# The hand-over from a gated delta-rule chain to expert tiles in another order, with 21 tiles in the first part

### What does this kernel compute?

```python
def step(S, inp):                       # over the 512 tokens of a sequence
    k_t, q_t, v_t, beta_t, a_t = inp
    S = S * a_t[..., None, None]
    kv_mem = jnp.einsum('bhd,bhde->bhe', k_t, S)
    delta = (v_t - kv_mem) * beta_t
    S = S + k_t[..., :, None] * delta[..., None, :]
    y_t = jnp.einsum('bhd,bhde->bhe', q_t, S)
    return (S, y_t)
...
ctx = _rmsnorm(ys, norm_w) * jax.nn.silu(gate)
attn = ctx @ Wo.T + bo
...
x = _layernorm(x + attn)
routing_indices = jnp.argmax(x @ router_w.T, axis=-1)
for e in range(8):                      # xe: the tokens of expert e
    ye = (silu(xe @ gate_w[e].T) * (xe @ up_w[e].T)) @ down_w[e].T
...
x = _layernorm(x + ye)
```

### What was edited?

The first part of the expert tiles covers seven windows of sorts, which makes it 21 tiles. In the last block TensorE runs 20 repeats of a product of 512 columns (the result is written over later), the last state copy stands ahead of the turned copy on ScalarE, and the router of that window moves into the hand-over, behind the delta sums. There the two late chunks of the output come behind the delta sums, two more repeats follow, the expert steps stand in other places, and the second table (`table_b`) starts inside the last routing. SyncE loads the first weights ahead of the wait for the sorts and issues the fill ahead of the last four weight loads of the first part. In the expert tiles the roots are taken over larger groups, the norms start at tile step 22 (before at step 14), the squares stand ahead of the silu from tile step 21 on, and the last four tiles' roots (three groups) are taken on ScalarE by logarithm and exponential.

```diff
-WA = 6
+WA = 7
...
         NR, NX, NV, NG, NH, NO = 32, 4, 24, 6, 3, 12
-        PE_TAIL, ACT_TAIL, DVE_TAIL = 6, 4, 6
...
         def finish_sync(eng):
 
-            fill_regions(eng)
-            for tile in range(TA, TA + NG - 1):
+            for tile in range(TA, TA + 4):
                 load_weights(eng, tile)
             eng.wait_ge(s_sorted, 16 * (NT - WA * TW))
             eng.wait_ge(s_pad, 16 * (1 + E))
             for tile in range(TA, TA + NG):
                 load_rows(eng, tile)
+            load_weights(eng, TA + NG - 2)
             for tile in range(TA, NF):
                 if tile + NG < NF:
                     load_rows(eng, tile + NG)
...
-            tile = step - 1
-            if 0 <= tile < NF:
-                after(eng, s_sum, tile)
-                after(eng, s_var, tile - 2)
-                A(res2_sq[tile % 2][:, :], res2[tile % NV][:, :], ACT.Square, scale=D ** -0.5,
-                  accum_out=var2[:, tile:tile + 1]).then_inc(s_var, 1)
+            def squares():
+                tile = step - 1
+                if 0 <= tile < NF:
+                    after(eng, s_sum, tile)
+                    after(eng, s_var, tile - 2)
+                    A(res2_sq[tile % 2][:, :], res2[tile % NV][:, :], ACT.Square, scale=D ** -0.5,
+                      accum_out=var2[:, tile:tile + 1]).then_inc(s_var, 1)
+
+            if step >= TA:
+                squares()
             tile = step + 2
             if 0 <= tile < NF:
                 after(eng, s_gate, tile)
                 after(eng, s_hid, tile - 2)
                 A(silu[tile % 2][:, :], g_ps(tile)[:, 0:IC * P], ACT.Silu).then_inc(s_silu, 1)
-
-        roots = [0] + list(range(TA - 4, NF - 3, 3)) + [NF - 2, NF - 1, NF]
+            if step < TA:
+                squares()
+
+        roots = [0, TA - 4, TA + 6, TA + 14, TA + 21, TA + 27] + list(range(TA + 31, NF - 3, 3))
+        ROOTS_POOL = len(roots) - 1
+        roots += [NF - 2, NF - 1, NF]
+        NORM = TA + 1
         root_of = {tile: n for n in range(len(roots) - 1) for tile in range(roots[n], roots[n + 1])}
 
...
-            if step < TA - 3:
+            if step < NORM:
                 return 0
-            done = max(n for n in range(len(roots)) if roots[n] <= max(step - 2, TA - 4)) if step < NF + 3 else -1
-            return min(roots[done], 8 + (4 * (step - (TA - 3)) + 2) // 3)
+            done = max(n for n in range(len(roots)) if roots[n] <= (step if n > ROOTS_POOL else step - 2))
+            return min(roots[done], 8 + (7 * (step - NORM) + 2) // 5)
...
-            for step in range(ACT_TAIL, NF + 4):
-                if step == TA - 3:
+            def last_root(n):
+                first, last = roots[n], roots[n + 1]
+                after(eng, s_var, last - 1)
+                nc.scalar.activation(rstd2[:, first:last], var2[:, first:last], ACT.Ln).then_inc(s_log, 1)
+                after(eng, s_log, n - ROOTS_POOL)
+                nc.scalar.activation(rstd2[:, first:last], rstd2[:, first:last], ACT.Exp, scale=-0.5).then_inc(s_rstd_last, 1)
+
+            for step in range(ACT_TAIL, NF + 1):
+                if step == NORM:
                     for tile in range(normed(step)):
                         norm(tile)
                 expert_act(eng, step)
-                if step > TA - 3:
+                if step == NF - 3:
+                    nc.scalar.preload_act_table_set("natural_log_exp_and_others")
+                for n in range(ROOTS_POOL, len(roots) - 1):
+                    if step == roots[n + 1]:
+                        last_root(n)
+                if step > NORM:
                     for tile in range(normed(step - 1), normed(step)):
                         norm(tile)
-            assert normed(NF + 3) == NF
...
             sent = 0
-            for n in range(len(roots) - 1):
+            for n in range(ROOTS_POOL):
                 a, b = roots[n], roots[n + 1]
                 after(eng, s_var, b - 1)
                 nc.gpsimd.tensor_tensor(rstd2[:, a:b], var2[:, a:b], minus_half[:, :].to_broadcast([P, b - a]), ALU.pow) \
                     .then_inc(s_rstd, 1)
-                until = min(a if n else 4, 4 * (n + 1))
+                until = b - 3 if n > 5 else b - 5
                 for tile in range(sent, until):
                     scatter(tile)
                 sent = max(sent, until)
...
             for n, step in enumerate(range(DVE_TAIL, NF + 1)):
-                if n < 3:
-                    table_b(eng, 6 * n, 6 * n + 6)
                 expert_dve(eng, step)
+                if n < 4:
+                    table_b(eng, (7, 9, 13, 15)[n], (9, 13, 15, n_table_b)[n])
...
+            def keep_busy(n, times):
+
+                def go():
+                    for _ in range(times):
+                        i = mm(y_ps[0], ident[:, :], w_proj[:, 0:4, :], start=True, stop=True, skip_group_check=True)
+                    return i
+                b.step(f"warm{n}", w, go)
...
                 y_chunks(w, 0)
+                b.wait(dve, "y_n7", p)
+
+                keep_busy(0, 8)
                 attention(p)
                 late_chunks("y1", 4, 6)
-                late_chunks("y1_6", 6, 7)
+                keep_busy(1, 4)
                 turn(p)
-                router(p)
+                keep_busy(2, 8)
                 return
 
             if b.tail:
-                late_chunks("y1_7", 7, 8)
                 b.wait(dve, "y_prod3", p)
-                y_deltas()
+                y_deltas("y_near")
+                late_chunks("y", 6, 8)
+                router(o)
+                keep_busy(3, 2)
                 y_sums(p, post_ps[:, 0:2 * T])
                 if not b.dry:
                     b.wait(act, "d_keep7", p)
@@ -860,23 +903,25 @@
                 residual(p)
                 if not b.dry:
                     expert_pe(b.eng, -1)
+                count(NW - 3)
+                if not b.dry:
                     expert_pe(b.eng, 0)
-                attention(p)
-                if not b.dry:
-                    expert_pe(b.eng, 1)
-                count(NW - 3)
-                if not b.dry:
-                    expert_pe(b.eng, 2)
-                turn(p)
-                if not b.dry:
-                    expert_pe(b.eng, 3)
                 b.wait(dve, "before", NW - 3)
                 b.wait(dve, "ends", NW - 3)
                 count(NW - 2)
+                if not b.dry:
+                    expert_pe(b.eng, 1)
+                attention(p)
+                if not b.dry:
+                    expert_pe(b.eng, 2)
+                    expert_pe(b.eng, 3)
+                    expert_pe(b.eng, 4)
+                turn(p)
+                if not b.dry:
+                    expert_pe(b.eng, 5)
                 router(p)
                 if not b.dry:
-                    expert_pe(b.eng, 4)
-                    expert_pe(b.eng, 5)
+                    expert_pe(b.eng, 6)
                 b.wait(dve, "before", NW - 2)
                 b.wait(dve, "ends", NW - 2)
                 count(NW - 1)
...
                 keep(NCH * w + 6)
+                keep(NCH * w + 7)
                 x1_turned(p)
-                keep(NCH * w + 7)
-                router_logits(p)
                 return
 
             if b.tail:
                 y_square()
+                router_logits(o)
                 y_root()
                 if not b.dry:
                     nc.scalar.preload_act_table_set("silu_and_others")
-                    for step in range(-3, 1):
+                    for step in range(-3, 2):
                         expert_act(b.eng, step)
                 variance(p)
                 b.step("ln_ln", p, lambda: A(rstd[:, :], var[:, :], ACT.Copy, bias=LN_EPS, scale=1.0 / D))
                 if not b.dry:
-                    expert_act(b.eng, 1)
+                    expert_act(b.eng, 2)
+                    expert_act(b.eng, 3)
                 x1(p)
                 if not b.dry:
-                    expert_act(b.eng, 2)
+                    expert_act(b.eng, 4)
                 x1_turned(p)
                 if not b.dry:
-                    expert_act(b.eng, 3)
+                    expert_act(b.eng, 5)
...
                 q_times_s(w, 2)
-                sort_to(w0 + 4, w0 + 6)
+                sort_to(w0 + 4, w0 + 7)
                 q_times_s(w, 3)
-                sort_to(w0 + 6, w0 + 8)
+                sort_to(w0 + 7, w0 + 10)
                 q_times_s(w, 4)
-                sort_to(w0 + 8, w0 + 10)
+                sort_to(w0 + 10, w0 + 12)
                 context(p)
                 q_times_s(w, 5)
-                sort_to(w0 + 10, w0 + 12)
+                sort_to(w0 + 12, w0 + 15)
                 q_times_s(w, 6)
-                sort_to(w0 + 12, w0 + 13)
...
-                w0 = SORTED[w - 1] + 13
+                w0 = SORTED[w - 1] + 15
...
-                sort_to(w0 + 10, w0 + 14)
+                sort_to(w0 + 10, w0 + 13)
                 b.wait(act, "ln_ln", p)
```

(93 more changed lines are left out.)

### What does the profiler show before the change?

How to read it: one execution, slowest core, us unless ns; L and a number is a source line. 1 busy time by engine, 2 the same in 40 slices (tenths; PEclk the granted TensorE clock), 3 DMA queues, 4 the chain that set the end, 5 groups by cost and what they waited for, 6 DMA issues and landing times.

```text
span 816.5 us, 13705 instructions
## 1 busy us (share of the span) xinstructions
PE 685.7 (84%) x3545; PEld 511.5 (63%) x3545; DVE 606.4 (74%) x1554; ACT 410.9 (50%) x1281; POOL 653.6 (80%) x800
## 2 busy tenths in 40 slices
PE   8779798898998989999999895876685877899990
PEld 3446465574755757657566574665574767889990
DVE  3899999999999999999999999997521512233330
ACT  6636555566555565565655652332121345455560
POOL 2889999999999999999999999985566155655564
PEclk9879899999999999999999997897695989999995
DMA  6823234232442334323342332173452355556630
GB/s 170 214 64 94 81 104 120 78 94 85 116 110 81 85 94 118 108 81 94 98 129 72 85 77 69 49 252 99 147 159 78 114 200 191 201 196 223 214 110 11
DMA packets 135917, 97.27 MB, mean 119 GB/s; under 512 B 95630, under 2 KB 110225, under 8 KB 135714
## 3 DMA queue, kind: packets, MB, share of 16 engines
q1 hardware_dynamic: 130514, 87.55, 36.2%
q0 software_dynamic: 4320, 8.43, 3.2%
q10 hardware_dynamic: 1008, 0.43, 0.2%
HBM read 39.80 MB, written 31.43 MB: 87 GB/s over the span
## 4 chain that ended last, share of the span: by engine, by line
DVE 42%; PE 24%; POOL 13%; issue 7%; another core or an unknown queue 4%; ACT 4%; DMA 2%; SPq 2%; DVEq 0%; ACTq 0%; POOLq 0%
PE banks L432 9%; DVE banks L1817 8%; DVE upd L1805 7%; DVE banks L1791 6%; DVE prod L1775 5%; PE banks L654 4%; DVE banks L1801 4%; DVE mix L1795 4%; PE banks L445 4%; POOL q_prod L1255 4%; DVE upd L1786 3%; POOL u L1255 2%; POOL solve L1255 2%; PE banks L424 1%
## 5 line engine op out<-in xcount | busy, mean ns | idle before, releaser
L1255 POOL TENSOR_TENSOR q_prod<-s_keep,q_gam 128x512 f32<-128x512 f32 x128 | 139.9, 1097 | 12.8 <-ACT s_keep L965 12.2
L707 PE MATMUL banks<-q_prod,ident 128*128 128x256 f32 x496 | 118.8, 394 | 22.0 <-POOL q_prod L1255 22.0
L542 DVE TENSOR_TENSOR hid<-banks,silu 128x384 f32<-128x384 f32 x71 | 39.6, 558 | 127.4 <-issue 48.9
L432 PE MATMUL banks<-xs_t,w_tile 128*128 128x128 f32 x852 | 114.7, 285 | 19.2 <-ACT xs_t L462 9.7
L965 ACT ACTIVATE s_keep<-banks 128x128 f32<-128x128 f32 x128 | 49.8, 389 | 159.6 <-DVE upd L1805 155.8
L707 PEld LDWEIGHTS banks<-q_prod,ident 128*128 128x128 f32 x496 | 95.6, 197 | 46.4 <-POOL q_prod L1255 33.1
L432 PEld LDWEIGHTS banks<-xs_t,w_tile 128*128 128x128 f32 x852 | 105.8, 199 | 25.4 <-ACT xs_t L462 13.4
L1817 DVE TENSOR_REDUCE banks<-upd 128x128 f32<-128x640 f32 x127 | 105.2, 828 | 7.6 <-ACT z_s L1194 0.5
L1791 DVE TENSOR_REDUCE banks<-prod 128x64 f32<-128x576 f32 x128 | 93.8, 733 | 0.0
L1775 DVE TENSOR_TENSOR prod<-banks,k_gam 128x512 f32<-128x512 f32 x128 | 88.4, 690 | 2.9
L654 PE MATMUL banks<-kkqk,ident 128*128 128x320 f32 (+2 forms) x272 | 82.5, 462 | 8.7 <-ACT y_rms L993 5.0
(11 more groups left out here) (214 smaller groups left out, 1470.2 us busy)
## 6 DMA issues: line engine op xcount, KB each, us to landing
w_tile<-gate_up_we SPq DMA_DIRECT2D x71, 352.0 KB
xs<-x_sorted SPq DMA_DIRECT2D x71, 64.5 KB, 2.4
x_ct<-in_x_ct SPq DMA_DIRECT2D x16, 256.0 KB, 3.2
k_dram<-kq_s SPq DMA_DIRECT2D x16, 256.0 KB, 2.9
q_dram<-kq_s SPq DMA_DIRECT2D x16, 256.0 KB, 3.7
out<-v_s SPq DMA_DIRECT2D x16, 256.0 KB, 2.7
out<-beta SPq DMA_DIRECT2D x16, 256.0 KB, 2.6
k_h<-k_dram SPq DMA_DIRECT2D x16, 256.0 KB, 3.0
```

The lines of the kernel that those rows point to most:

```text
L432: last = mm(ps(tile)[:, c * P:(c + 1) * P], w_tile[tile % NG][:, g * I + c * P:g * I + (c + 1) * P], xs_t[tile % NX][:, :], start=True, st ...
L707: i = mm(out, ident[:, :], q_prod[m][:, :, d, :], start=(m == 0 and d == 0), stop=(d == DH - 1), skip_group_check=True)
L1255: b.step(label, win, lambda: tt(out, x, y, op))
```

### How long did it take before?

| | |
|---|---|
| time, median of 3 (lowest to highest) | 822.77 us (820.98 to 825.48) |
| the profiled execution: time, span | 818.27 us, 816.5 us |
| mean granted TensorE clock | 0.918 of full speed |
| busy: TensorE, VectorE, GpSimd, ScalarE | 685.7, 606.4, 653.6, 410.9 us |
| chain of waits: VectorE, TensorE, GpSimd, issue | 42%, 24%, 13%, 7% |

### Faster or slower?

Slower: a run takes 2.3% more time than it did.

| | before | changed |
|---|---|---|
| time, median of 10 (lowest to highest) | 821.22 us (818.89 to 825.48) | 839.58 us (837.51 to 845.79) |
| ratio to before, 95% interval | | 1.0231 (1.0202 to 1.026) |
| the profiled execution: time, span | 818.27 us, 816.5 us | 836.93 us, 834.9 us |
| busy: TensorE, VectorE, GpSimd, ScalarE | 685.7, 606.4, 653.6, 410.9 us | 702.1, 607.9, 647.8, 413.4 us |
| chain of waits: "another core or an unknown queue" | 4% | 6% |

The account below looks back on a forecast made before the run. TensorE was taken to pace the expert tiles but mostly to wait for others in the hand-over. The terms 10 + 6 + 2 + 1.6 - 2 = 17.6 us saved gave 805 us, range 794 to 817.

Parts of the forecast that it names:

- Four tiles moved out of the second part: Second part of the expert tiles: with 21 tiles in the first part, four leave it at 2.5 us each, saving 10 us.
- The hole ahead of the second part: Hand-over between first and second part, 640.91 to 660.60: about 19 us, long enough to hold the four moved tiles.
- 6 us of filling and loading: Hand-over: fill ahead of the last weight loads, one load fewer before the rows; 6 of 16.3 us saved.
- 2 us at the end of the attention chain: End of the attention chain: last state copy goes first, repeats and fill waits take part back; 2 us saved.
- The feared way to a slower end: Last window: repeats fill no wait, so sums, routing and sorts come 24 us later, 829 us; slower had 0.06.
- 1.6 us from the last roots on ScalarE: The end: ScalarE's own roots spare the three GpSimd does between its last scatters, about 1.6 us saved.
- 2 us back for the eight first norms inside the second part: Second part: the eight norms that start the scaling fall there instead of in the hole, costing 2 us.

### Why was the prediction wrong?

The prediction was 805 us, 794 to 817, faster with 0.88; the kernel took 839.58 us, 1.0231 times the time before.

The main cause: while GpSimd issues indirect DMAs in a long row, TensorE's products reach ScalarE and VectorE late, so that TensorE in turn waits for them. This acts in two places. In the second part the larger root groups make rows of 5 to 8 scatters out of three or four. The latest sum at such a row starts 4.3 to 8.8 us after the end of its down product; in the kernel before it is 1.8 to 3.7 us at the rows of three and four, the first and the last two rows apart, where it is less. Put alone into the kernel before, the larger groups took it to 844.15 us, 1.0327 (1.0282 to 1.0372) of its time, more than the whole change cost; taken alone out of the changed kernel, they gave back about half of the loss (827.66 us, 1.011, 1.0069 to 1.0152). In the hand-over 19 sorts in a row hold up the last routing: with one small operation behind every second sort and nothing else altered, the changed kernel took 817.46 us, 0.9996 (0.9963 to 1.0028) of the time before, and its second part began at 646.28 instead of 669.75 us. Such a row is not new: the kernel before had 16 sorts and a stall of its own, and was not run with such operations between them, so how much it would have gained as well is not known.

Step by step:

- Four tiles moved out of the second part, at 2.5 us a tile: 10 us. The price was taken from the kernel before, but the change alters it: the same 50 tiles took 146.3 us, 2.93 us each, where they had taken 124.4 us, 2.49 us each. This is the step that failed most, by 22 us: 13.7 us more idle time of TensorE, and 8.3 us of products that took longer, as the granted clock fell from 1.00 to 0.93. The prediction put no price on the larger root groups and on the scatters that hang on them; it reckoned only with the last roots.
- The hole ahead of the second part, read as about 19 us, holds the four tiles, and 6 us of filling and loading go out of the way: 16 us in all with the four tiles. This was misread. The gated product that ends at 640.91 is that of tile 9 of the first part's tiles 0 to 16, not the last; six more follow up to 654.9 us, and TensorE stood idle for 5.68 us only. The hole did close (0.35 us were left), which gained 7.4 us between the transposes of tiles 16 and 21. But tile 16 came 6.0 us later, in a hand-over where ScalarE got the turned rows of the last window 12.7 us and a gate product 20.5 us late. Tile 21 was transposed at 669.75 us, and at 671.16 us before: 1.4 us instead of 16. With the sorts spaced, tile 21 stands at 646.28 us.
- 2 us at the end of the attention chain, after the cost of the repeats. The state copy ran 2.8 us earlier, and without the repeats the kernel took 836.32 us, 1.022 (1.0165 to 1.0276): no effect that can be told apart. The feared way to a slower end, all 22 repeats in the path for 24 us, did not happen either; the kernel was slower for another reason.
- 1.6 us from the last roots on ScalarE. From the last down product to the end it was 21.0 us and is 18.8 us: 2.2 us, near the forecast, though the roots were not tested by themselves.
- 2 us back for the eight first norms inside the second part: not tested by itself.

What would have given the cause away was in the profile of the kernel before: during its 16 sorts in a row ScalarE and VectorE stood idle for 7.46 and 16.07 us with the releaser "remote", and behind six of the seven rows of four scatters around its second part TensorE waited 0.8 to 1.8 us. The prediction does not mention these waits and did not ask what they hang on.

With both kinds of row broken up by spacers the changed kernel took 806.95 us, 0.9814 (0.9768 to 0.986) of the time before, near the 0.978 that the forecast of 805 us was of its 822.77 us. That this is near the forecast does not bear out its sum, as the spacers also work on a stall that the kernel before had. What stays open is the rest of the second part: with the roots over three tiles it took 137.4 us, with spaced scatters 140.2 us, and before it took 124.4 us. In both, TensorE waits longer (19.0 and 17.6 us idle, 10.3 before) and its products run in part at the lower clock (0.97 and 0.92, 1.00 before). What makes these waits was not run alone; rows of four, pauses too short, the size of the groups, and ScalarE's new order and rate of norms are candidates.

### What carries over to other kernels?

When indirect DMAs of GpSimd are gathered into larger groups, ask what the other engines receive during the group, and not only what GpSimd saves: here TensorE stood idle for 0.8 to 1.8 us behind rows of four scatters of the kernel before, and mostly for 2 to 6 us behind rows of five to ten. The wait can cost twice, as the twelve products behind one took 2.93 us at a granted clock of 0.50 instead of 1.50 us at 1.00. Match each late reader to its own product by counting, as the product that stands last before the wait can belong to the next tile. Idle time with the releaser "remote" on two engines at once, whose inputs ended long before, is a stretch to be set against GpSimd's issues before any order of work is changed around it. A small operation between the DMAs, or other useful GpSimd work, is a cheap test; in the changed kernel, behind every second sort, it was worth 2%.

### What did the runs show of the hardware?

What TensorE has finished can reach its readers much later than the profile's end of it. In the row of 19 sorts, issued every 1.27 us, a gate product that ended at 615.0 by the profile released its reader at 635.5. At rows of 5 to 8 scatters the latest reader of a down product was 4.3 to 8.8 us late. For the copy of the last window's turned rows the delay was 12.7 us in the row of 19 sorts, and 0.6 us when no more than two sorts stood in a row with 0.88 us of other work behind them. ScalarE's results were not seen late in the same way: TensorE started at 709.33, 0.05 us after the copy that it needed (709.00 + 0.28).

Whether a product itself ended late or only its signal is not told by these rows, since TensorE's ends are modelled. But more than the signals was held up. In the row of 16 sorts of the kernel before, TensorE started its own products late, with nothing that the profile shows to wait for (timeline of the kernel before):

```profile
614.36 0.37 PE L781 MATMUL banks<-w_r,x_ct 128*128 128x8 f32 x1 [0.87 <-issue]
615.79 0.37 PE L781 MATMUL banks<-w_r,x_ct 128*128 128x8 f32 x1 [1.06 <-issue]
617.20 0.17 PE L781 MATMUL banks<-w_r,x_ct 128*128 128x8 f32 x1 [1.05 <-issue]
```

These products start 1.4 us apart. Eight of the same form took 1.88 us in all at 626.98 in the changed kernel, at the same granted clock of 0.50. The Trainium skill ("Perfetto Trace Analysis", section "Tensor Engine Instruction (MATMUL, LD_WEIGHTS)") says that the end of a TensorE instruction is estimated from its size and an SBUF delay, and that the semaphore is pushed only after PSUM has acknowledged the bytes. By that, the trace agrees: a signal can come long after the end that is shown, here 4.9 us behind the one at 704.06. Which resource the indirect DMAs share with TensorE was not tried.
